# An attention block's tail: output rows loaded and halved in the last tile, x1 read back chunk by chunk

## The chip, the cores and the metric

The kernel runs on the 8 cores of one Trainium2 chip, in one launch. The metric is device time in microseconds (us) of the slowest core. All times below are us unless marked otherwise.

## What is computed

The reference applies two layers to x of shape (2, 384, 96, 96). `_gn` is a group norm over 32 groups without weights.

```
x = x + attention(_gn(x))       # layer 0
x = x + displaced_conv(_gn(x))  # layer 1
```

Layer 0 has 12 heads of 32 channels. Six of them attend inside 2x2 windows (`_hifi`), six attend from all 9216 pixels to the 2304 means of 2x2 windows (`_lofi`). Each half has its own output projection (192 x 192 and a bias), and the two halves of the channels are put side by side. Layer 1 shifts each of several channel groups by a rounded offset and convolves it with a 5x5 Gaussian whose centre is the rest of the offset; both are separable, so each channel group is two matrix products with a 96 x 96 table.

## The kernel before

Four cores work on each of the two images, two of each role. A HIGH core does the window attention, a LOW core the global one; `roles` holds the role in a register, and each engine's program branches on it. Each core then projects, adds x and convolves 96 of the 384 channels by itself; no data passes between cores. What follows is of the LOW cores, which end last.

**Global attention** (`global_attention`) runs 36 tiles: 6 heads by 6 chunks of 1536 pixels. A tile has 9 pairs of key blocks. TensorE makes scores (L1161), ScalarE their exponentials into `probs` (L1237), TensorE weighs the values with them (`weigh`, L1172). For the row sums GpSimd adds the two blocks of a pair in place with an accumulating DMA (`join`, L1285) and adds the pairs up in `prob_sum` (`add`, L1300), two pairs behind the joins. TensorE folds the sum over the partitions when the next tile is at its pair 5 (`fold`), ScalarE moves it out (`move_sum`, L1252), VectorE transposes and inverts it (`turn`, `invert`, `turn_back`, L1337 to L1348), ScalarE spreads it (L1263), and GpSimd divides (`divide`, L1308) into `o_norm`. SyncE stores `o_norm` to `attention_out` in DRAM (`save_o`, L1098). In the last tile only four pairs are joined (`LAST_ADDED`); TensorE sums the others itself. VectorE's main work, the maxima of the next tile's scores (L1363), ends in tile 34, as there is no tile 36.

Chunks 0 and 1 of the attention output (all six heads' rows of 1536 pixels) are loaded into `att_early` in tiles 32 and 33 (L1110). The block ends when SyncE has seen the last store and both early loads land.

**Output projection** (`output_projection`) works on the 6 chunks. ScalarE makes an f16 high half of a chunk (`high`, L1472), VectorE and GpSimd its low half (the f32 value less the high half; L1522, L1493). TensorE runs four units of 6 matmuls per chunk (L1510), ScalarE evicts each unit with the bias (L1485), VectorE adds it to x in `xb` (L1535), which gives x1, and takes the statistics of the second group norm (L1540). SyncE loads x and the later chunks of attention in turn (L1455, L1446), then the tables of layer 1 (`taps`), and stores x1 chunk by chunk (L1463). The weights are split into halves on ScalarE and VectorE at the start (L1474, L1518).

**Displaced convolution** (`displaced_convolution`) needs x1 in another layout: image rows on the partitions instead of channels. SyncE waits until all of x1 is stored and reads it back from DRAM into `xc` in 4 pieces of 24 channels (L1597, L1599). VectorE finishes the group statistics, then normalises piece by piece (L1684); TensorE does the first product (L1625) and the second (L1636), VectorE adds x1 (L1692), SyncE stores.

All DMAs that SyncE issues go through one queue (q1 on the page); the joins go through GpSimd's (q0).

Of the kernel before, what the change touches and what calls it, by code (L numbers as in the profile page):

```python
# [914 lines left out]
def global_attention(nc, roles, q_dram, k_dram, v_dram, m_dram, att_dram, att_early, q_ring, k_ring, v_ring, max_split, step_value):  # L915
# [16 lines left out]
    EARLY = att_early.shape[1]  # L932
# [40 lines left out]
    with ExitStack() as ctx:  # L973
# [17 lines left out]
        o_norm = sb("o_norm", [LANES, QUARTER])  # L991
# [9 lines left out]
        inv_step, early_in, part_set = sem("inv_step"), sem("early_in"), sem("part_set")  # L1001
        last_read, last_summed, last_moved = sem("last_read"), sem("last_summed"), sem("last_moved")
        maxqk_done, max_read, m_ready = sem("maxqk_done"), sem("max_read"), sem("m_ready")
        o_ready, o_saved, dve_step = sem("o_ready"), sem("o_saved"), sem("dve_step")
# [55 lines left out]
        def _(sp):  # L1060
# [38 lines left out]

            with sp.If(roles["sync"] == LOW):  # L1100
                move_max(0)
                for t in range(TILES):
                    if t > 0:
                        if t + SLOTS - 1 < TILES:
                            load_q(t + SLOTS - 1)
                    c = t - (TILES - CHUNKS) - 2
                    if 0 <= c < EARLY:

                        sp.wait_ge(o_saved, 16 * (TILES - CHUNKS + c + 1))
                        sp.dma_start(att_early[:, c, :, :], att_dram[:, c * QT:(c + 1) * QT].rearrange("(t p) n -> p t n", p=att_early.shape[0])).then_inc(early_in, 16)  # L1110
# [216 lines left out]
        def _(dve):  # L1327
# [53 lines left out]
            with dve.If(roles["vector"] == LOW):  # L1381
# [23 lines left out]
def output_projection(nc, roles, x_mine, att_dram, att_early, w_out_sb, bias, xb, x1_saved, x1_dram, x1_stats, taps_dram, taps, taps_in):  # L1405
# [6 lines left out]
    EARLY = att_early.shape[1]  # L1412
# [5 lines left out]
    PAIRS = 3  # L1418
    PIECES = TOK // STAT

    with ExitStack() as ctx:
# [5 lines left out]

        att_late = sb("att_late", [LANES, CHUNKS - EARLY, KT, TOK])
        ah, al = sb("ah", [LANES, PAIRS, KT, TOK], f16), sb("al", [LANES, PAIRS, KT, TOK], f16)
        y = sb("y", [M, YR, WIN])  # L1430
        wh, wl = sb("pwh", [LANES, KT, M], f16), sb("pwl", [LANES, KT, M], f16)
        stats = sb("x1_bn", [M, CHUNKS * PIECES * 6])
        ps = ctx.enter_context(nc.psum_tensor("proj_ps", [128, PS, 512], f32))
        w_hi_set, w_set = sem("pw_hi_set"), sem("pw_set")
        att_in, x_in = [sem(f"att_in{c}") for c in range(CHUNKS)], [sem(f"px_in{c}") for c in range(CHUNKS)]
# [4 lines left out]
        def att(c):  # L1440
            return att_early[:, c, :, :] if c < EARLY else att_late[:, c - EARLY, :, :]

        @block.sync
        def _(sp):
# [3 lines left out]
            with sp.If(roles["sync"] == HIGH):  # L1448
                for c in range(EARLY):
                    load(c)  # L1450
            with sp.If(roles["sync"] == LOW):
                for c in range(EARLY):
                    sp.sem_inc(att_in[c], 16)
# [12 lines left out]
        def _(act):  # L1466
            def high(c):
                act.wait_ge(att_in[c], 16)
                if c >= PAIRS:

                    act.wait_ge(unit_done, WN * (c - PAIRS + 1))
                nc.scalar.activation(ah[:, c % PAIRS, :, :], att(c), ACT.Identity).then_inc(high_done, 1)  # L1472

            nc.scalar.mul(wh[:, :, :], w_out_sb[:, :, :], W_UP).then_inc(w_hi_set, 1)  # L1474
            for c in range(PAIRS - 1):
                high(c)
            for c in range(CHUNKS):
                if c + PAIRS - 1 < CHUNKS:
                    high(c + PAIRS - 1)
# [9 lines left out]
        def _(pool):  # L1489
            for c in range(CHUNKS):  # L1490

                pool.wait_ge(high_done, c + 1)
                nc.gpsimd.tensor_tensor(al[:, c % PAIRS, 0, :], att(c)[:, 0, :], ah[:, c % PAIRS, 0, :], ALU.subtract).then_inc(low_done, 1)  # L1493

        @block.tensor
        def _(pe):
            pe.wait_ge(w_set, 1)
            for c in range(CHUNKS):

                pe.wait_ge(high_done, c + 1)  # L1500
                pe.wait_ge(low_done, c + 1)
                pe.wait_ge(low_done2, c + 1)
                for i in range(WN):
# [5 lines left out]
                    for m, (kt, a, b) in enumerate(terms):  # L1509
                        last = nc.tensor.matmul(ps[0:M, u % PS, 0:WIN], (wh, wl)[a][:, kt, :],  # L1510
                                                (ah, al)[b][:, c % PAIRS, kt, i * WIN:(i + 1) * WIN],
# [4 lines left out]
        def _(dve):  # L1516
            dve.wait_ge(w_hi_set, 1)
            nc.vector.scalar_tensor_tensor(wl[:, :, :].rearrange("p a b -> p (a b)"), w_out_sb[:, :, :].rearrange("p a b -> p (a b)"),  # L1518
                                           W_UP, wh[:, :, :].rearrange("p a b -> p (a b)"), ALU.mult, ALU.subtract).then_inc(w_set, 1)
            def low(c):  # L1520
                dve.wait_ge(high_done, c + 1)
                nc.vector.tensor_tensor(al[:, c % PAIRS, 1:, :], att(c)[:, 1:, :], ah[:, c % PAIRS, 1:, :], ALU.subtract).then_inc(low_done2, 1)  # L1522

            for c in range(PAIRS - 1):
                low(c)
            for c in range(CHUNKS):
                if c + PAIRS - 1 < CHUNKS:
                    low(c + PAIRS - 1)
# [16 lines left out]
def displaced_convolution(nc, x1_dram, x1_saved, x1_saves, to_groups, eye, x1_stats, taps, taps_in, out):  # L1545
# [5 lines left out]
    C = x1_dram.shape[0]  # L1551
    S, P = taps.shape[0], taps.shape[2]
    NG = to_groups.shape[1]
# [6 lines left out]
    with ExitStack() as ctx:  # L1560
# [6 lines left out]
        xc = sb("xc", [S, N, CH, S])  # L1567
# [3 lines left out]
        conv_norm = sb("conv_norm", [S, 2, NG])  # L1571
        to_g = sb("to_g96", [C, NG])
        eye_sb = sb("eye_sb", [NG, NG])
        ones = sb("ones_g", [NG, S])
        mean_sq = sb("mean_sq1", [C, 2])
        square = sb("square1", [C, 1])
        group = sb("group1", [NG, 2])
        root, newton = sb("root1", [NG, 1]), sb("newton1", [NG, 1])
        diag = sb("diag", [NG, 2, NG])
        mid_ps = ctx.enter_context(nc.psum_tensor("mid_ps", [128, 2, 2, 512], f32))  # L1580
        out_ps = ctx.enter_context(nc.psum_tensor("conv_ps", [128, 2, 2, 512], f32))
        c_in, c_norm, first_done, mid_done = [sem(f"c_in{n}") for n in range(N)], sem("c_norm"), sem("first_done"), sem("mid_done")
        second_done, res_done, c_out = sem("second_done"), sem("res_done"), sem("c_out")
        const_in, step, to_act, from_act = sem("t_in"), sem("t_step"), sem("t_to_act"), sem("t_from_act")
# [237 lines left out]
```

## Time and profile before

| | |
|---|---|
| median of 3 runs | 1763.3 (1761.94 to 1765.47) |
| the profiled execution's own time | 1762.14 |
| its span, on core 6, the slowest | 1760.2 |
| spans of the LOW cores 0, 2, 4, 6 | 1754.4, 1757.1, 1757.2, 1760.2 |
| spans of the HIGH cores 1, 3, 5, 7 | 580.0, 580.8, 580.5, 578.9 |
| busy, share of core 6's span | PE 90%, DVE 82%, POOL 79%, ACT 67% |

The profile is one execution. Its span runs from the first to the last instruction of a core, 1.9 less than that execution's own time. PE is TensorE, DVE VectorE, ACT ScalarE, POOL GpSimd, SP SyncE; SPq is SyncE's DMA-issuing queue. Busy shares are means over the whole span, most of which is the attention loop; the places of the change lie in its last 160 us and are read from the trace.

### The profile page before, as it was taken

What the parts mean: (1) busy time and instruction counts of PE and PEld (TensorE: products, weight loads), DVE (VectorE), ACT (ScalarE), POOL (GpSimd) and SP (SyncE); (2) the same over time, 40 slices, a digit from 0 to 9 for tenths busy, and PEclk for the clock granted to TensorE, in tenths of its full rate; (3) what the DMA queues carried; (4) which work ended last, traced back from release to release, by engine and by line L of the source; (5) the groups of instructions that cost most, each with busy time, mean ns of one, the idle gap of its engine ahead of it and who ended that gap; (6) DMA issues with size and microseconds to landing.
All of it is one profiled execution on the core that took longest, in us unless ns stands there. A gap on an engine that the chain in (4) does not pass through costs nothing. (4 is left out here: it accounts for less than half of the span.)

```text
span 1760.2 us, 28640 instructions; the slowest of 8 cores (578.9 to 1760.2 us)
## 1 busy us (share of the span) xinstructions
PE 1586.5 (90%) x10806; PEld 628.2 (36%) x10806; DVE 1441.0 (82%) x2129; ACT 1182.3 (67%) x2226; POOL 1392.8 (79%) x702
## 2 busy tenths in 40 slices
PE   0199799999999999999999999999999999998568
PEld 0055432333333333333333333333333333332248
DVE  7678787998889889888888988889889888970194
ACT  1288365777777777777777777777777777767442
POOL 3156246889998999999999899999899999889430
PEclk9999898999999999999999999999999999999778
DMA  9656357989999999999999999999999999999486
GB/s 288 242 155 206 87 119 161 185 180 191 198 198 204 199 200 198 197 199 201 202 198 199 207 197 194 200 201 204 199 202 203 195 196 199 207 200 191 100 238 148
DMA packets 113291, 338.43 MB, mean 192 GB/s; under 512 B 51226, under 2 KB 58746, under 8 KB 112026
## 3 DMA queue, kind: packets, MB, share of 16 engines
q0 software_dynamic: 45936, 250.89, 71.9%
q1 hardware_dynamic: 66986, 84.74, 16.7%
q8 instruction: 88, 1.44, 0.3%
q10 hardware_dynamic: 224, 0.88, 0.1%
q14 instruction: 57, 0.47, 0.1%
HBM read 57.80 MB, written 25.88 MB: 48 GB/s over the span
## 5 line engine op out<-in xcount | busy, mean ns | idle before, releaser
L1363 DVE TENSOR_REDUCE part_max<-max_ps 128x1 f32<-128x512 f32 x1575 | 1149.9, 789 | 146.0 <-PE max_ps L1148 145.8
L1237 ACT ACTIVATE probs<-score_ps 128x512 f32<-128x512 f32 x1944 | 1001.4, 607 | 336.8 <-PE score_ps L1161 329.0
L1300 POOL TENSOR_TENSOR prob_sum<-prob_sum,probs 128x1536 f32<-128x1536 f32 x247 | 999.4, 4046 | 6.3 <-DMA probs<-probs 6.1
L1161 PE MATMUL score_ps<-q_ring,k_ring 98*128 98x512 f16 x1944 | 648.8, 384 | 17.8 <-DMA q_ring<-maxima 6.2
L1148 PE MATMUL max_ps<-k_ring,q_ring 96*128 96x512 f16 (+1 forms) x2100 | 619.8, 360 | 18.7 <-DVE max_split L1378 7.3
L1172 PE MATMUL out_ps<-probs,v_ring 128*32 128x384 f32 x5184 | 488.1, 494 | 0.0
L1285 POOL DMA_DIRECT2D probs<-probs x319 | 421.2, 1336 | 84.3 <-PE out_ps L1172 73.6
L1161 PEld LDWEIGHTS score_ps<-q_ring,k_ring 98*128 98x128 f16 x1944 | 187.2, 97 | 512.3 <-ACT probs L1237 324.1
L1148 PEld LDWEIGHTS max_ps<-k_ring,q_ring 96*128 96x128 f16 x2100 | 201.5, 97 | 187.6 <-DVE max_split L1378 23.5
L1172 PEld LDWEIGHTS out_ps<-probs,v_ring 128*32 128x32 f32 x5184 | 135.8, 109 | 217.9 <-issue 145.0
L1300 POOL TENSOR_TENSOR prob_sum<-probs 128x1536 f32<-128x1536 f32 x36 | 126.4, 3511 | 49.2 <-issue 45.7
L1308 POOL TENSOR_TENSOR o_norm<-out_sb,recip 128x384 f32<-128x384 f32 x36 | 58.4, 1621 | 13.0 <-DVE recip L1348 13.0
L724 PE MATMUL lring_ps<-lxh,wh 128*96 128x512 f16 x108 | 42.0, 389 | 20.1 <-ACT lxh L791 16.3
L1337 DVE STREAM_TRANSPOSE sum_t<-sum_sb 128x384 f32<-128x384 f32 x36 | 20.4, 567 | 44.7 <-ACT sum_sb L1252 33.6
L261 PE MATMUL g_ps<-mean_sq,to_g 128*32 128x2 f32 x6 | 0.4, 191 | 61.7 <-DVE mean_sq L216 61.7
L1252 ACT ACTIVATE sum_sb<-score_ps 128x384 f32<-128x384 f32 x35 | 17.2, 490 | 56.1 <-PE score_ps L1180 56.1
L829 POOL TENSOR_TENSOR pool<-pool,lxn 128x384 f32<-128x384 f32 x30 | 49.5, 1649 | 2.4
L829 POOL TENSOR_TENSOR pool<-lxn 128x384 f32<-128x384 f32 x15 | 14.9, 996 | 45.5 <-DVE pl L858 45.5
L853 DVE TENSOR_TENSOR lxl<-lxn,lxh 128x1536 f16<-128x1536 f32 x18 | 35.3, 1967 | 16.2 <-ACT lxh L791 16.2
L724 PE MATMUL lring_ps<-lxl,wh 128*96 128x512 f16 x108 | 41.9, 388 | 0.0
L724 PE MATMUL lring_ps<-lxh,wl 128*96 128x512 f16 x108 | 41.8, 387 | 0.0
L1510 PE MATMUL proj_ps<-ah,pwh 96*96 96x384 f16 x48 | 19.0, 397 | 25.0 <-POOL al L1493 18.4
(153 smaller groups left out, 850.9 us busy)
## 6 DMA issues: line engine op xcount, KB each, us to landing
probs<-probs POOLq DMA_DIRECT2D x319, 768.0 KB, 8.3
x_ring<-x SPq DMA_DIRECT2D x18, 768.0 KB, 7.3
pieces<-x SPq DMA_DIRECT2D x8, 1536.0 KB, 24.0
q_ring<-q_parts SPq DMA_DIRECT2D x96, 96.0 KB, 6.2
q_parts<-q_st SPq DMA_DIRECT2D x24, 288.0 KB, 3.2
attention_out<-o_norm SPq DMA_DIRECT2D x36, 192.0 KB
att_late<-attention_out SPq DMA_DIRECT2D x4, 1152.0 KB, 19.5
xb<-x_mine SPq DMA_DIRECT2D x6, 576.0 KB, 21.4
```

Source lines behind the costliest of these rows:

```text
L724: last = nc.tensor.matmul(ring_ps[0:M, bank, 0:width], (wh, wl)[a][:, ct, col + mt * M:col + (mt + 1) * M], moving, start=m == 0, stop=m = ...
L829: nc.gpsimd.tensor_tensor(pool4[:, ct, :], first, view[:, i], ALU.add).then_inc(summed, 1)
L853: nc.vector.tensor_tensor(xl[:, s % 2, ct, :], xn[:, ct, :], xh[:, s % 2, ct, :], ALU.subtract).then_inc(xl_done, 1)
L1148: last = nc.tensor.matmul(max_ps[:, b, to:to + n], q_ring[0:3 * D, t % SLOTS, qb * LANES:(qb + 1) * LANES], k_ring[0:3 * D, t // CHUNKS % ...
L1161: nc.tensor.matmul(score_ps[:, n % SCORE_BANKS, :], k_ring[0:3 * D + 2, t // CHUNKS % 2, kb * LANES:(kb + 1) * LANES], q_ring[0:3 * D + 2, ...
L1172: last = nc.tensor.matmul(out_ps[quarter * D:(quarter + 1) * D, 0:QUARTER], v_ring[:, t // CHUNKS % 2, kb * D:(kb + 1) * D], slot(t, kb)[: ...
L1237: nc.scalar.activation(probs[:, kb % RING, at:at + BANK], score_ps[:, n % SCORE_BANKS, :], ACT.Exp, scale=SCALE).then_inc(drained, 1)
L1285: pool.dma_start(slot(t, 2 * pair), slot(t, 2 * pair + 1), accum_op=ALU.add).then_inc(paired[turn % 3], 16)
L1300: nc.gpsimd.tensor_tensor(whole, first, slot(t, 2 * pair), ALU.add).then_inc(adds_done, 1)
L1308: nc.gpsimd.tensor_tensor(o_norm[:, :], out_sb[:, t % 2, :], recip[:, :], ALU.mult).then_inc(o_ready, 1)
L1337: nc.vector.transpose(sum_t[:, :, :].rearrange("p a b -> p (a b)"), sum_sb[:, :]).then_inc(inv_step, 1)
L1363: nc.vector.tensor_reduce(out, src, AX.X, ALU.max).then_inc(last_read if ends_tile(g) else max_read, 1)
```

## The change

- `att_early` and `att_late` are replaced by `att_ring` of three chunks. The loads of chunks 0 and 1 move from tiles 32 and 33 to behind the store of tile 33. Chunk 2 follows when four pairs of tile 35 are weighed, chunk 3 when chunk 0 is halved, chunk 4 when chunk 1 is halved and tile 34 is stored. Chunk 5 is loaded in the projection, when chunk 2 is halved and all of attention is stored.
- VectorE makes the halves of the weights and of chunks 0 and 1 in the last tile (`output_weights`, `early_halves`).
- The attention block no longer waits for the last store.
- The halves of the later chunks are shared out anew: VectorE makes the second row block of the low half for chunks 2, 3 and 5, GpSimd the first, and both for chunk 4.
- `xc` becomes a view of `att_ring`. x1 is read back by SyncE inside the projection's loop, a chunk (16 image rows of 96 channels) at a time: chunks 0 to 3 together when chunk 3 is stored and all halves are made, then 4, then 5, each when its store has landed. The convolution waits for all six.

The diff, cut to what the text speaks of:

```diff
+def early_halves(nc, dve, c, att_ring, early_h, early_l, att_in, high_made, halves_made):
+    dve.wait_ge(att_in, 16)
+    for kt in range(KT):
+        nc.vector.tensor_copy(early_h[:, c, kt, :], att_ring[:, c, kt, :]).then_inc(high_made, 1)
+    for kt in range(KT):
+        dve.wait_ge(high_made, KT * c + kt + 1)
+        nc.vector.tensor_tensor(early_l[:, c, kt, :], att_ring[:, c, kt, :], early_h[:, c, kt, :], ALU.subtract).then_inc(halves_made, 1)
...
# global_attention, SyncE
-                    c = t - (TILES - CHUNKS) - 2
-                    if 0 <= c < EARLY:
-                        sp.wait_ge(o_saved, 16 * (TILES - CHUNKS + c + 1))
-                        sp.dma_start(att_early[:, c, :, :], att_dram[...]).then_inc(early_in, 16)
...
-                    if t > 0:
+                    if 0 < t < TILES - 1:
                         save_o(t - 1)
+                for c in range(HALVED):
+                    load_att(c)
+                sp.wait_ge(pv_done, PAIRS * (TILES - 1) + LAST_ADDED)
+                load_att(HALVED)
+                sp.wait_ge(halves_made, KT)
+                load_att(HALVED + 1)
+                save_o(TILES - 2)
+                sp.wait_ge(halves_made, KT * HALVED)
+                load_att(HALVED + 2)
                 save_o(TILES - 1)
-                sp.wait_ge(o_saved, 16 * TILES)
-                sp.wait_ge(early_in, 16 * EARLY)
...
# global_attention, VectorE
+                        if t == TILES - 1 and pair == 0:
+                            output_weights(nc, dve, w_out_sb, pwh, pwl, pw_made)
+                            for c in range(HALVED):
+                                early_halves(nc, dve, c, att_ring, early_h, early_l, att_in[c], high_made, halves_made)
...
# output_projection, SyncE
             for c in range(CHUNKS):
                 sp.dma_start(xb[:, c, :], x_mine[:, c * TOK:(c + 1) * TOK]).then_inc(x_in[c], 16)
-                if c + EARLY < CHUNKS:
-                    load(c + EARLY)
+            with sp.If(roles["sync"] == LOW):
+                sp.wait_ge(o_saved, 16 * o_saves)
+            sp.wait_ge(low_done, pool_lows(HALVED))
+            sp.wait_ge(low_done2, lows_by[HALVED])
+            load(CHUNKS - 1)
...
             for c in range(CHUNKS):
                 sp.wait_ge(added, WN * (c + 1))
                 sp.dma_start(x1_dram[:, c * TOK:(c + 1) * TOK], xb[:, c, :]).then_inc(x1_saved, 16)
+                if c == BACK_FROM:
+                    sp.wait_ge(high_done, CHUNKS - HALVED)
+                    sp.wait_ge(low_done, pool_lows(CHUNKS - 1))
+                    sp.wait_ge(low_done2, len(BY_DVE))
+                if c >= BACK_FROM:
+                    sp.wait_ge(x1_saved, 16 * (c + 1))
+                    for back in range(c + 1) if c == BACK_FROM else (c,):
+                        rows = xc[back * ROWS:(back + 1) * ROWS, :, :, :].rearrange("y n c x -> y (n c) x")
+                        sp.dma_start(rows, x1_dram[:, back * TOK:(back + 1) * TOK].rearrange("c (y x) -> y c x", x=IMW)).then_inc(xc_in, 16)
...
# output_projection, ScalarE (RING is 3)
-                if c + PAIRS - 1 < CHUNKS:
-                    high(c + PAIRS - 1)
+                if c + RING < CHUNKS:
+                    high(c + RING)
...
# output_projection, VectorE (DVE_LOWS is {0: 3, 3: 5})
+            low(HALVED)
             for c in range(CHUNKS):
-                if c + PAIRS - 1 < CHUNKS:
-                    low(c + PAIRS - 1)
...
+                if c in DVE_LOWS:
+                    low(DVE_LOWS[c])
...
# displaced_convolution
-            sp.wait_ge(x1_saved, 16 * x1_saves)
-            sp.dma_start(xc[:, 0, :, :], image(x1_dram, 0)).then_inc(c_in[0], 16)
-            for n in range(1, N):
-                sp.dma_start(xc[:, n, :, :], image(x1_dram, n)).then_inc(c_in[n], 16)
...
-                dve.wait_ge(c_in[n], 16)
+                if n == 0:
+                    dve.wait_ge(xc_in, 16 * xc_loads)
```

On VectorE, at the end of attention, this stood before (names: `max_split` is the last tile's maxima, `sum_t` and `recip` the row sums; three tiles' transposes follow one another, one is shown):

```order
L1378 SCALAR_TENSOR_TENSOR max_split<-max_ps,max_split 128x32
L1337 STREAM_TRANSPOSE sum_t<-sum_sb 128x384
L1341 RECIPROCAL sum_t<-sum_t 128x12
L1348 STREAM_TRANSPOSE recip<-recip_t 128x384
L1337 STREAM_TRANSPOSE sum_t<-sum_sb 128x384
```

In the changed kernel, at the same place:

```order
L1406 SCALAR_TENSOR_TENSOR max_split<-max_ps,max_split 128x32
L1365 STREAM_TRANSPOSE sum_t<-sum_sb 128x384
L1369 RECIPROCAL sum_t<-sum_t 128x12
L1376 STREAM_TRANSPOSE recip<-recip_t 128x384
L918 TENSOR_SCALAR pwh<-w_out_sb 96x192
L920 SCALAR_TENSOR_TENSOR pwl<-w_out_sb,pwh 96x192
L930 CAST early_h<-att_ring 96x1536 x2
L933 TENSOR_TENSOR early_l<-att_ring,early_h 96x1536 x2
L930 CAST early_h<-att_ring 96x1536 x2
L933 TENSOR_TENSOR early_l<-att_ring,early_h 96x1536 x2
L1365 STREAM_TRANSPOSE sum_t<-sum_sb 128x384
```

The halves stand between the transposes of tile 33 and those of tile 34.

On SyncE's queue the projection and the start of the convolution read, before (`x` here is x1 in DRAM, the same name as in the trace):

```order
L1446 DMA att_late<-attention_out 96x2x1536
L1455 DMA xb<-x_mine 96x1536 x2
L1459 DMA taps<-taps_stored 96x2304
L1463 DMA x<-xb 96x1536 x6
L1421 UNCONDITIONAL_BRANCH
L1591 UNCONDITIONAL_BRANCH
L1593 DMA to_g<-to_groups_mine 96x8
L1594 DMA eye_sb<-identity 8x8
L1597 DMA xc<-x 96x24x96
L1599 DMA xc<-x 96x24x96 x3
```

and in the changed kernel:

```order
L1498 DMA xb<-x_mine 96x1536 x6
L1499 COMPARE_AND_BRANCH
L1499 UNCONDITIONAL_BRANCH
L1489 DMA att_ring<-attention_out 96x2x1536
L1507 DMA to_g<-to_groups_mine 96x8
L1508 DMA eye_sb<-identity 8x8
L1509 DMA taps<-taps_stored 96x2304
L1513 DMA x<-xb 96x1536 x4
L1523 DMA att_ring<-x 16x96x96 x4
L1513 DMA x<-xb 96x1536
L1523 DMA att_ring<-x 16x96x96
L1513 DMA x<-xb 96x1536
```

The readbacks moved ahead of the last two stores, write 16 partitions each instead of 96, and there are six of 576 KB (four together, one between the last two stores, one behind the last) instead of four of 864 KB.

## Rows read from the trace of the kernel before

**Rows 1.** Spans and clocks of the cores: one of the four that end early.
```profile
core 7: 578.9 us, clock 0.802
```

**Rows 2.** Chain of work that ended last: start us, us, what.
```profile
1658.71 1.28 ACT L1474
...
1668.01 11.35 PE proj_ps L1510 x48
...
1708.83 3.61 DMA x<-xb
...
1712.46 6.18 DMA xc<-x
```

**Rows 3.** Waits of SyncE's queue, 1560 to 1762 us: total us, times, longest.
```profile
SPq L1100 <- DMA attention_out<-o_norm: 3.9, 1, 3.9
```

**Rows 4.** ScalarE's timeline: moves of the row sums (start us, us, what).
```profile
1466.24 0.49 ACT L1252 ACTIVATE sum_sb<-score_ps 128x384 f32<-128x384 f32 x1 [1.40 <-PE score_ps L1180]
...
1504.89 0.49 ACT L1252 ACTIVATE sum_sb<-score_ps 128x384 f32<-128x384 f32 x1 [1.40 <-PE score_ps L1180]
...
1625.75 0.49 ACT L1252 ACTIVATE sum_sb<-score_ps 128x384 f32<-128x384 f32 x1 [1.55 <-PE score_ps L1180]
```

**Rows 5.** SyncE's timeline: stores of attention, an early load.
```profile
1484.63 0.58 SPq L1098 DMA_DIRECT2D attention_out<-o_norm  x1
...
1534.84 0.32 SPq L1110 DMA_DIRECT2D att_early<-attention_out  x1
...
1607.57 0.58 SPq L1098 DMA_DIRECT2D attention_out<-o_norm  x1
```

**Rows 6.** DMA issues: KB each, us from issue to landing.
```profile
xb<-x_mine SPq DMA_DIRECT2D x1, 576.0 KB, 5.4
...
att_late<-attention_out SPq DMA_DIRECT2D x1, 1152.0 KB, 28.9
...
x<-xb SPq DMA_DIRECT2D x1, 576.0 KB, 21.8
```

**Rows 7.** Windows: the last three columns are granted clock, DMA share, GB/s.
```profile
99.00:100.00 1.00, 1.00 (x8) 0.76 (x7) 1.00 (x1) 1.00 (x2) 1.00 (x1) 1.00 0.79 187
113.00:115.00 2.00, 1.33 (x7) 0.49 (x4) 2.00 (x3) 2.00 (x4) 0.00 (x0) 1.00 1.00 409
1600.00:1620.00 20.00, 17.03 (x122) 4.67 (x114) 0.16 (x1) 16.30 (x34) 20.00 (x11) 1.00 0.90 182
1664.00:1668.00 4.00, 0.00 (x0) 0.02 (x1) 3.10 (x2) 1.68 (x1) 4.00 (x2) 0.50 1.02 238
1700.00:1704.00 4.00, 4.00 (x14) 2.60 (x13) 3.97 (x8) 2.21 (x5) 0.00 (x0) 0.50 0.98 372
1722.00:1726.00 4.00, 4.00 (x27) 4.00 (x27) 1.67 (x2) 0.80 (x2) 0.00 (x0) 0.50 1.29 231
```

**Rows 8.** ScalarE's timeline in the projection.
```profile
1691.83 2.76 ACT L1472 ACTIVATE ah<-att_late 96x3072 f16<-96x3072 f32 x1 [2.75 <-DMA att_late<-attention_out]
1694.50 1.96 ACT L1485 ACTIVATE y<-proj_ps,bias 96x384 f32<-96x384 f32 x4
```

**Rows 9.** VectorE's timeline in the projection.
```profile
1680.79 3.81 DVE L1522 TENSOR_TENSOR al<-att_late,ah 96x1536 f16<-96x1536 f32 x1
...
1706.86 1.94 DVE L1535 TENSOR_TENSOR xb<-y,xb 96x384 f32<-96x384 f32 x4
1708.84 1.88 DVE L1540 BATCH_NORM_STATS2 x_bn<-xb 96x6 f32<-96x512 f32 x3
```

**Rows 10.** SyncE's timeline early on: loads into 32 partitions each.
```profile
97.07 1.91 SPq L648 DMA_DIRECT2D q_ring<-q_st  x3
```

**Rows 11.** GpSimd's timeline in attention's last tile.
```profile
1620.62 4.15 POOL L1300 TENSOR_TENSOR prob_sum<-prob_sum,probs 128x1536 f32<-128x1536 f32 x1
```

**Rows 12.** GpSimd's timeline in the projection.
```profile
1672.47 4.67 POOL L1493 TENSOR_TENSOR al<-att_late,ah 96x1536 f16<-96x1536 f32 x1
1679.89 3.09 POOL L1493 TENSOR_TENSOR al<-att_late,ah 96x1536 f16<-96x1536 f32 x1 [2.75 <-ACT ah L1472]
```

More of the change, by code:

```diff
@@ L931, in global_attention @@
     CHUNKS = PIX // QT
-    EARLY = att_early.shape[1]
+    HALVED = early_h.shape[1]
+    KT = att_ring.shape[2]
     TILES = HEADS * CHUNKS
@@ L1402, in _, with output_projection @@
                     step(TILES - 1)
-def output_projection(nc, roles, x_mine, att_dram, att_early, w_out_sb, bias, xb, x1_saved, x1_dram, x1_stats, taps_dram, taps, taps_in):
+def output_projection(nc, roles, x_mine, att_dram, bias, xb, x1_saved, x1_dram, x1_stats, taps_dram, taps, taps_in,
+                      att_ring, early_h, early_l, att_in, high_made, halves_made, w_out_sb, pwh, pwl, pw_made, o_saved, o_saves,
+                      to_groups, eye, to_g, eye_sb, const_in, xc, xc_in):
     f32, f16 = mybir.dt.float32, mybir.dt.float16
@@ L1417, in output_projection @@
     PS = 8
-    PAIRS = 3
+    RING = HALVED + 1
     PIECES = TOK // STAT
+    BY_DVE = (2, 3, 5)
+    BACK_FROM = 3
+    ROWS = TOK // IMW
+    DVE_LOWS = {0: 3, 3: 5}
+    lows_by = [BY_DVE.index(c) + 1 if c in BY_DVE else None for c in range(CHUNKS)]
     with ExitStack() as ctx:
@@ L1440, in att, with halves, pool_lows @@
         def att(c):
-            return att_early[:, c, :, :] if c < EARLY else att_late[:, c - EARLY, :, :]
+            return att_ring[:, c % 3, :, :]
+        def halves(c):
+            return (last_h[:, :, :], last_l[:, :, :]) if c % RING == HALVED else (early_h[:, c % RING, :, :], early_l[:, c % RING, :, :])
+        def pool_lows(c):
+            return sum(1 if n in BY_DVE else 2 for n in range(HALVED, c + 1))
         @block.sync
@@ L1468, in high @@
                 act.wait_ge(att_in[c], 16)
[L1469 to L1476, printed above, removed]
+                if c >= RING:
+                    act.wait_ge(unit_done, WN * (c - RING + 1))
+                nc.scalar.activation(halves(c)[0], att(c), ACT.Identity).then_inc(high_done, 1)
+            high(HALVED)
             for c in range(CHUNKS):
-                if c + PAIRS - 1 < CHUNKS:
-                    high(c + PAIRS - 1)
+                if c + RING < CHUNKS:
+                    high(c + RING)
                 for u in range(WN * c, WN * (c + 1)):
@@ L1509, in _ @@
                     for m, (kt, a, b) in enumerate(terms):
-                        last = nc.tensor.matmul(ps[0:M, u % PS, 0:WIN], (wh, wl)[a][:, kt, :],
-                                                (ah, al)[b][:, c % PAIRS, kt, i * WIN:(i + 1) * WIN],
+                        last = nc.tensor.matmul(ps[0:M, u % PS, 0:WIN], (pwh, pwl)[a][:, kt, :],
+                                                halves(c)[b][:, kt, i * WIN:(i + 1) * WIN],
                                                 start=m == 0, stop=m == len(terms) - 1)
@@ L1516, in _ @@
         def _(dve):
-            dve.wait_ge(w_hi_set, 1)
-            nc.vector.scalar_tensor_tensor(wl[:, :, :].rearrange("p a b -> p (a b)"), w_out_sb[:, :, :].rearrange("p a b -> p (a b)"),
-                                           W_UP, wh[:, :, :].rearrange("p a b -> p (a b)"), ALU.mult, ALU.subtract).then_inc(w_set, 1)
+            with dve.If(roles["vector"] == HIGH):
+                output_weights(nc, dve, w_out_sb, pwh, pwl, pw_made)
+                for c in range(HALVED):
+                    early_halves(nc, dve, c, att_ring, early_h, early_l, att_in[c], high_made, halves_made)
             def low(c):
[L1521 to L1525, printed above, removed]
+                dve.wait_ge(high_done, c - HALVED + 1)
+                nc.vector.tensor_tensor(halves(c)[1][:, 1:, :], att(c)[:, 1:, :], halves(c)[0][:, 1:, :], ALU.subtract).then_inc(low_done2, 1)
+            low(HALVED)
             for c in range(CHUNKS):
-                if c + PAIRS - 1 < CHUNKS:
-                    low(c + PAIRS - 1)
                 dve.wait_ge(x_in[c], 16)
@@ L1764, in displaced_attention_kernel @@
         taps_in = ctx.enter_context(nc.semaphore("taps_in"))
[L1765 to L1769 removed]
+        xc_in = ctx.enter_context(nc.semaphore("xc_in"))
```

106 lines of the change are left out of this document (62 added, 44 removed).

## The prediction

> **What bounds the kernel now.** I read the spans first: the four window-attention cores are done at 579 us [rows 1], so only the four global-attention cores set the time, and core 6, the slowest, stands for them. I number its tiles 0 to 35 as the code does; the change touches tiles 32 to 35 and all that follows.
>
> The chain of waits [rows 2] gives the tail. The projection block opens at 1658.71 with ScalarE's table load, the first projection matmul runs at 1668.01, the last store of x1 is issued at 1708.83 and takes 3.61, and the first readback into `xc` is issued at 1712.46 and takes 6.18, to 1718.64. From there the convolution runs to 1760.2. It is not touched, and only the first of four readbacks stands ahead of it. So the change is worth what it moves the moment 1718.64.
>
> **Part 1, attention's last tiles.** Before, the projection opens after SyncE has seen the last attention store land: a wait of 3.9 [rows 3]. That wait goes; the block opens at about 1658.71 - 3.9 = 1654.8.
>
> Two early loads of 1152 KB leave tiles 32 and 33. The moves of the row sums show what they cost [rows 4]: an undisturbed tile is 1504.89 - 1466.24 = 38.65, and the three tiles behind 1504.89 take 120.86, which is 4.9 over 3 x 38.65. On SyncE the stores, which GpSimd releases, take 122.94 over three tiles, 7.0 too much [rows 5]; so each load holds GpSimd's joins up by some 3.5, as it moves through the same DMA engines.
>
> The same two loads now stand behind the store of tile 33. Without the old ones that store comes at 1607.57 - 7.0 = 1600.6, and GpSimd then still has the joins that the last sum of tile 34 needs. They cost again up to 2 x 3.5 = 7.0. Gain and cost cancel: I take 0. The bounds are -7.0 (the joins are through in time) and +6.3 (rival 3 below). The 8 VectorE instructions of the halves and the two of the weights stand where VectorE has nothing but tile 34's transposes behind them; those wait for 1625.75 anyway [rows 4]. I cost them at nothing; if att_ring landed late they would hold up the transposes, and with them ScalarE's spread. The third and fourth load, the store of tile 34 and the fifth load then stand one behind another on SyncE; the last store is needed only by chunk 5's load, and I cost that at nothing too.
>
> **Part 2, the projection.** Its matmuls can start at once, as chunks 0 and 1 and the weights are halved. That takes 13 us off the first matmul, but it isn't what ends last. The six loads of x are now issued first, then SyncE waits for chunk 2's halves and issues chunk 5's load. The first load of x took 5.4 to land [rows 6], 2.5 of that at 238 GB/s [rows 7] for 0.59 MB, so data starts 2.9 behind an issue at 1655.2. Six of them (3.54 MB, 14.9) end at 1673.0 and chunk 5 (1.18 MB, 5.0) lands at 1678.0, where it landed at 1662.9 + 28.9 = 1691.8 before [rows 6].
>
> ScalarE makes chunk 5's high half ahead of chunk 2's evictions: 2.76, then 1.96 for four evictions [rows 8]. So chunk 2's adds start near 1681.2. VectorE then does chunk 2 (adds 1.94, statistics 1.88), chunk 3 (the same) and chunk 5's low half, 3.81 beside GpSimd's [rows 9]: 1681.2 + 7.7 + 3.8 = 1692.7. Chunk 3's store is issued at 1687.0 and has landed by then. The work of chunks 4 and 5 adds 7.6 on VectorE, to about 1700, where it was 1708.8. By its arithmetic alone the projection would end 8 to 9 earlier.
>
> **Part 3, the readback.** `xc` now lies on att_ring, so the first four readbacks wait for the last low half, 1692.7. After that SyncE's loop is serial: store of chunk 4, wait for its landing, its readback, store of chunk 5, wait, its readback; and the convolution's first instruction waits for all six. A store issued behind loads lands behind them: the first one of x1 took 21.8 [rows 6] with the loads of x and the taps ahead of it. So the stores of chunks 4 and 5 land behind the readback ahead of them. The start-up of a readback is 6.18 [rows 2] less 0.885 MB at 231 GB/s [rows 7], 2.3. A store adds 0.59 MB at 372 GB/s, 1.6. With r for one readback of 0.59 MB, the convolution may start at 1692.7 + 2.3 + 4r + 1.6 + (2.3 + r) + 1.6 + (2.3 + r) = 1702.8 + 6r. All 6r stand on the path, where one piece of 0.885 MB did before.
>
> r is the cost that no row shows: each readback writes 16 partitions (rows of the image), where the old ones wrote 96. The windows [rows 7] give loads into 128 partitions at 409 GB/s (113 to 115), into 96 at 238 with rows of 6 KB and at 231 with rows of 384 B, and stores out of 96 at 372. So it is not the row's length that holds a load at 238, and fewer partitions go with a lower rate. The nearest row has 32: three loads of 96 KB into `q_ring`, issued from 97.07 on [rows 10], at 187 GB/s with a DMA share of 0.79 (99 to 100). At a full share that would be 237. The upper end is that the rate stays at 231: r = 2.55. The lower end is half of 187, 94 GB/s: r = 6.3. I take half of 237, 118 GB/s, because 16 is half of the 32 of the nearest row: r = 5.0.
>
> The Trainium skill, SBUF — State Buffer, section "Door 1: The DMA port swizzle", states a measured 104 GB/s for partitions 0 to 15, since they reach 4 of 16 ports. By that r would be 5.7 and the start 1736.8; its 189 GB/s for 32 partitions fits the 187 of the trace, and no run here shows 16.
>
> **Sum.** 1702.8 + 30 = 1732.8, against 1718.64: 14.2 later, with 0 from part 1. The profiled execution (1762.14, span 1760.2) becomes 1776.3. It lies 1.2 below the median of the runs shown, so the forecast is 1763.3 + 14.2 = 1777.5, in short 1777. At 94 GB/s it is 1785.
>
> **Rivals.** A measurement of this kernel can tell about 0.2%, 3.5 us, from no change.
>
> 1. The rate doesn't fall: r = 2.55, start 1718.1, time 1762.8, not slower. For it: 32 partitions at 0.79 share and 96 at full share give the same rate per busy engine. Against it: 409 falls to 238 from 128 to 96. It decides at 1702.8 + 6r = 1718.64, r = 2.64 or 223 GB/s: above that the change doesn't lose. Several us either way come from part 2's 1692.7.
>
> 2. The two loads in tile 34 cost nothing, as tile 35 joins only four pairs and the DMA share is 0.90, not 1 (1600 to 1620) [rows 7]. Then the 7.0 on GpSimd stays gained: 1770.5 with the low rate, 1755.8 with the full one.
>
> 3. VectorE's halves hold up GpSimd's sums. An add of GpSimd takes 4.15 at the place [rows 11] and fold of tile 34 waits for the last one. Beside a VectorE subtraction GpSimd's own took 4.67 instead of 3.09 [rows 12], 1.58 more. Four instructions of chunk 0 in that stretch are 6.3: 1783.5. For it: VectorE does nothing there before. Against it: GpSimd will often wait for a join anyway.
>
> **How the numbers follow.** Forecast 0.50, rival 1 0.25, rival 2 0.17, rival 3 0.08. The forecast and rival 3 are slower (0.58). Rival 1 stands 0.5 below the median with several us on both sides: 0.10 faster, 0.12 the same, 0.03 slower. Rival 2 is faster where the rate holds (0.10) and slower where it doesn't (0.07). So faster 0.20, same 0.12, slower 0.68. The range goes from 1757, which takes in rival 1 with the projection some 6 early and leaves out rival 2 at the full rate, to 1787, just above the bound of 94 GB/s. The likeliest case alone runs from 1769 to 1787.
>
> **What would show it.** Right: the four readbacks issued near 1693, each taking 4 to 6.5 at 90 to 150 GB/s with idle PE beside them, the last landing 10 us or more later than 1718.64; first projection matmul near 1655; the move of tile 34's row sum within 5 us of 1625.75. Wrong: readbacks at 200 GB/s or more, or that row sum 5 us and more away, or the readbacks issued well before 1688.

## The result and the profile after

The changed kernel takes 1792.2 us (median; 1790.01 at the least), the kernel before 1764.4 in the same session: a ratio of 1.016, 95% interval 1.0142 to 1.0178. It is slower by some 28 us, twice the 14 that were forecast. The ratios leave out the executions in which a whole die ran slower, the medians count all, and where only one or two others were left, their times stand alone.

The profiled execution took 1791.41. Core 2 ends last.

```profile
core 2: 1789.6 us, clock 0.967
```

Its chain of waits, against [rows 2] (start us, us, what):

```profile
1661.90 1.28 ACT L1532
...
1670.74 14.99 DMA att_ring<-attention_out
...
1697.31 3.83 DMA x<-xb
1701.22 0.32 SPq L1523
...
1713.45 16.36 DMA x<-xb
1729.82 0.30 SPq L1523
...
1730.17 9.27 DMA x<-xb
1739.45 8.36 DMA att_ring<-x
...
1747.91 1.68 DVE xcn L1732 x2
```

The first four readbacks are issued from 1701.22 on, the store of chunk 4 lands behind them at 1729.81, and then every transfer waits for the one ahead. The first normalise starts at 1747.91, where it started at 1718.74. Ahead of that, ScalarE's moves of the row sums, against [rows 4]:

```profile
1506.87 0.49 ACT L1280 ACTIVATE sum_sb<-score_ps 128x384 f32<-128x384 f32 x1 [1.40 <-PE score_ps L1208]
...
1545.52 0.49 ACT L1280 ACTIVATE sum_sb<-score_ps 128x384 f32<-128x384 f32 x1 [1.40 <-PE score_ps L1208]
...
1583.51 0.49 ACT L1280 ACTIVATE sum_sb<-score_ps 128x384 f32<-128x384 f32 x1 [1.11 <-PE score_ps L1208]
...
1627.59 0.49 ACT L1280 ACTIVATE sum_sb<-score_ps 128x384 f32<-128x384 f32 x1 [9.33 <-PE score_ps L1208]
...
1652.82 0.49 ACT L1286 ACTIVATE sum_sb<-max_ps 128x384 f32<-128x384 f32 x1 [1.44 <-PE max_ps L1208]
```

Tiles 32 and 33 are undisturbed now (38.65 and 37.99 apart); tile 34's sum comes 44.08 behind, with 9.33 of idle time ahead of it, and the last one 25.23 later. The last one of the kernel before:

```profile
1649.63 0.49 ACT L1258 ACTIVATE sum_sb<-max_ps 128x384 f32<-128x384 f32 x1 [1.44 <-PE max_ps L1180]
```

From there to the table load that opens the projection it is 9.08 in both kernels: 1649.63 to 1658.71 [rows 2], and 1652.82 to 1661.90. So the wait of [rows 3] is gone and nothing came of it. What SyncE waits for at the block's end besides its own stores (total us, times, longest), before and then after:

```profile
SPq L973 <- PEq L973: 0.7, 1, 0.7
```

```profile
SPq L996 <- PEq L996: 4.3, 1, 4.3
```

In the kernel before, SyncE already waited 0.7 for something else behind its own store. Without the wait for the store, it waits for that alone, 4.3.

**One yardstick for all runs.** The slowest core's move of tile 31's row sum lies ahead of what was edited, but for the old load of chunk 0 (issued at 1493.80 in the kernel before), and the interval up to it is the same with that load and without: 38.65 and 38.66. It varies from 1500.74 to 1511.09 between the profiled executions. So I compare profiles by the time from that move to the convolution's first normalise (the last row sum counts from that move too, the opening from the last row sum):

| kernel | its slowest core | last row sum | opening behind it | first normalise |
|---|---|---|---|---|
| before | 6 | 144.74 | 9.08 | 213.85 |
| after | 2 | 145.95 | 9.08 | 241.04 |
| e1_old_readback | 4 | 145.50 | 9.09 | 219.02 |
| e1b_old_readback_next_block | 2 | 144.80 | 9.09 | 213.43 |
| e4_back_behind_all | 0 | 144.18 | 9.23 | 243.55 |
| e3_64_rows_at_once | 0 | 146.82 | 9.09 | 229.20 |
| e8_rows_spread | 2 | 144.90 | 9.09 | 221.07 |
| e2b_before_32_rows | 4 | 145.96 | 9.08 | 228.58 |
| e5_divide_on_vector | 0 | 144.55 | 4.43 | 236.29 |
| f1b_divide_and_old_readback | 4 | 143.14 | 4.99 | 209.05 |
| f2b_loads_in_32_33 | 0 | 145.61 | 4.44 | 209.64 |
| f4_loads_after_joins | 6 | 139.72 | 12.73 | 214.70 |
| f5_loads_late_store_first | 2 | 141.03 | 4.48 | 208.98 |

### The profile page after: what moved, and what is told of

It is laid out like the page before. It is cut to its first block and busy times, and to the rows that moved or that the text cites. A ratio compares the mean times of both kernels' runs of the same rounds, so it can differ in the third digit from the quotient of the medians.

```text
span 1789.6 us, 28643 instructions; the slowest of 8 cores (617.8 to 1789.6 us)
## 1 busy us (share of the span) xinstructions
PE 1589.1 (89%) x10806; PEld 629.6 (35%) x10806; DVE 1458.5 (81%) x2135; ACT 1176.7 (66%) x2223; POOL 1389.0 (78%) x701
## 5 line engine op out<-in xcount | busy, mean ns | idle before, releaser
L205 DVE BATCH_NORM_STATS2 gn_stats<-pieces 128x6 f32<-128x512 f32 x54 | 32.7, 678 | 11.0 <-DMA pieces<-x 10.9
L1208 PE MATMUL score_ps<-prob_sum,ones 128*32 128x384 f32 x280 | 29.8, 498 | 9.0 <-POOL prob_sum L1328 8.9
```

The lines of the kernel that those rows point to most:

```text
L205: nc.vector.bn_stats(stats[:, ct, at:at + 6], pieces[:, n % BUFS, i * STAT:(i + 1) * STAT])\
```

## The experiments

The theory after the result: the readback into 16 partitions costs about 6.1 each instead of 5.0, and the block's end is set by something else than SyncE's wait. The rival: the loss that was not forecast lies in attention and the projection.

### The readback taken back

e1_old_readback replaces the readback in the projection's loop.

```diff
-                if c >= BACK_FROM:
-                    sp.wait_ge(x1_saved, 16 * (c + 1))
-                    ...
+            sp.wait_ge(x1_saved, 16 * CHUNKS)
+            for n in range(4):
+                sp.dma_start(xc[:, n, :, :], x1_dram[n * 24:(n + 1) * 24].rearrange(...)).then_inc(xc_in[n], 16)
```

> Against the changed kernel, x1 is read back as before: behind all six stores, in four pieces of 24 channels into 96 partitions, each normalised as it lands. All else of the change stays. Theory A (the readback into 16 partitions costs nearly all of the loss): the last add stays at 1709.5, its store lands 3.6 later, the first piece 6.2 after that, so the convolution's first normalise moves from 1747.9 to 1719.3 and the time from 1792.2 to about 1763.6, that of the kernel before. Rival B (the attention block and the projection that open later carry the part of the loss that was not forecast, 14 of 28): the time only falls by 14, to 1778.

Measured: 1772.4, ratio 1.0049 (1.0031 to 1.0067). Neither theory: 20 of the 28 came back, not 28 and not 14. SyncE's and VectorE's timelines show why:

```profile
1711.19 11.27 SPq L1519 DMA_DIRECT2D att_ring<-x  x4
```

```profile
1709.42 0.64 DVE L1602 BATCH_NORM_AGGREGATE x_stats<-x_bn 96x2 f32<-96x108 f32 x1
1722.94 0.14 DVE L1739 MEMSET ones_g<- 8x96 f32 x1 [12.88 <-PEq L1460]
```

The four issues keep SyncE in the projection's block for 11.27. VectorE waits 12.88 for that block's end and only then starts the group statistics. I had put the old readback in a place where it hadn't stood. e1b_old_readback_next_block issues the same four DMAs in the convolution's block:

> As the run with the old readback (four pieces of 24 channels into 96 partitions behind all stores), but issued in the convolution's block, as before the change, not at the end of the projection's. Theory A (what was left in that run, 16 us from the first readback's issue to the first normalise where 6.3 stood before, is SyncE's 11.3 of issuing four readbacks, which holds the projection's block open, and the group statistics behind it): the first normalise comes 6.3 behind the first issue, so the time falls by 9 to 10 against that run's 1772.4, to 1763, about that of the kernel before. Rival B (the readback itself is slower on this layout): 16 from issue to normalise again, 1772.

Two executions took 1760.12 and 1760.39. In its chain the readback's landing and nothing else stands ahead of the first normalise:

```profile
1703.17 3.61 DMA x<-xb
...
1706.79 9.21 DMA att_ring<-x
```

On this core it took 9.21, on the other three 6.6 to 6.9 from issue to normalise. By the yardstick 27.2 were lost and 27.6 are back. Theory A holds: with the readback of before, all else of the change, taken together, costs nothing that shows on the cores that end last.

### Early or late

e4_back_behind_all sets `BACK_FROM` to 5.

> Against the changed kernel, all six readbacks into 16 partitions are issued together when the last store has landed. Theory A (the whole 6r stand on the path in either case, an early start of four saves only one start-up and the stores' share): last add 1709.5, landing 3.6 later, then 2.3 + 6 x 6.1 = 38.9, so the convolution starts at 1752.0 instead of 1747.9, time 1796. Rival B (the early start hides four readbacks beside the projection's arithmetic): it starts four r later, 24, time 1816.

Measured: 1796.4, ratio 1.0202 (1.016 to 1.0244); 2.5 more than the changed kernel on the yardstick. Theory A: issuing four of six readbacks ahead of the last stores hides almost nothing, as the projection's own work ends 8 behind the first issue. All six run here with nothing beside them for most of the time (the last three columns are granted clock, DMA share, GB/s):

```profile
1725.00:1735.00 10.00, 0.00 (x0) 0.00 (x0) 0.00 (x0) 0.00 (x0) 0.00 (x0) 0.50 1.38 93
```

A window of the changed kernel in which its first four readbacks move, with all compute engines idle:

```profile
1715.00:1725.00 10.00, 0.00 (x0) 0.00 (x0) 0.00 (x0) 0.00 (x0) 0.00 (x0) 0.50 1.37 94
```

### What sets the rate

Three patterns with the same bytes and the same rows of 384 bytes. e3_64_rows_at_once reads chunks 0 to 3 back by one DMA:

```diff
-                    for back in range(c + 1) if c == BACK_FROM else (c,):
-                        rows = xc[back * ROWS:(back + 1) * ROWS, :, :, :].rearrange(...)
+                    first = 0 if c == BACK_FROM else c
+                    rows = xc[first * ROWS:(c + 1) * ROWS, :, :, :].rearrange(...)
```

> Against the changed kernel, chunks 0 to 3 are read back by one DMA into 64 partitions, not by four into 16 each; the other two stay. Theory A (the number of partitions that a DMA writes sets its rate): 32 partitions had 187 GB/s in the kernel before and 16 have 92, so 64 should have at least 187, 2.36 MB take 12.6 or less plus 2.3 of start-up, where the four took from 1701.2 to about 1727.5 with their share; the convolution starts 11 to 14 earlier and the time is 1778 to 1781. Rival B (the pattern of rows of 384 bytes, or the address range in DRAM, sets the rate, not the partitions): 92 GB/s again, no change within 1.

Measured: 1780.1, ratio 1.0088 (1.0061 to 1.0115). By the time it is theory A, but 64 partitions run at 166, not at the 187 or more that I wrote:

```profile
1712.00:1716.00 4.00, 0.00 (x0) 0.00 (x0) 0.64 (x1) 0.00 (x0) 0.00 (x0) 0.50 1.33 166
```

e2b_before_32_rows puts three readbacks of 32 partitions into the kernel before, in place of its four pieces:

```diff
-            sp.dma_start(xc[:, 0, :, :], image(x1_dram, 0)).then_inc(c_in[0], 16)
-            ...
+            for b in range(3):
+                rows = xc[b * 32:(b + 1) * 32, :, :, :].rearrange("y n c x -> y (n c) x")
+                sp.dma_start(rows, x1_dram[:, ...].rearrange(...)).then_inc(c_in[0], 16)
```

> The kernel before with x1 read back by three DMAs into 32 partitions each, behind all stores, in place of four into 96; the convolution waits for all three. The rate of this pattern alone is measured: 16 partitions had 92 GB/s and 64 had 167 in the runs so far. Theory A (the rate follows the ways into SBUF that the partitions reach, and 64 in a row reach no more than 32): about 167 again, 3.54 MB in 21.2 plus 2.3, so the convolution starts 17.3 later than before, 1781. Rival B (the rate goes with the number of partitions, between the two): about 115 to 130, 30 plus 2.3, 26 later, 1790.

Measured: 1776.4, ratio 1.009 (1.0058 to 1.0123). Rival B falls. The rate is above theory A's 167 too: three neighbouring DMAs of 32 partitions run at 205, more than one of 64.

```profile
1718.00:1720.00 2.00, 0.00 (x0) 0.00 (x0) 0.00 (x0) 0.00 (x0) 0.00 (x0) 0.50 1.35 205
```

So 16 neighbours have 93, 32 have 205, 64 have 166 and 96 have 231 [rows 7]. That isn't in proportion to their number. e8_rows_spread keeps the 16, and moves them apart:

```diff
-                        rows = xc[back * ROWS:(back + 1) * ROWS, :, :, :].rearrange("y n c x -> y (n c) x")
+                        rows = xc[back::CHUNKS, :, :, :].rearrange("y n c x -> y (n c) x")
```

> Against the changed kernel, each readback writes 16 partitions again, but every sixth one (c, c+6, ... c+90) and not 16 in a row; the bytes, the rows of 384 bytes and the order stay. The image's rows are permuted by it, so the convolution's values are changed. Theory A (where the 16 partitions lie sets the rate: neighbours share the same few ways into SBUF): near the 231 GB/s of the readback into 96 partitions, r = 2.55, so 6 x 3.5 = 21 earlier, 1771. Rival B (the number of partitions, 16, or the bytes per partition set the rate): 90 to 94 GB/s again, 1792.

One execution took 1771.7, 20.0 less on the yardstick. Theory A. The image's rows land in another order, so the values are not the reference's; rows, bytes and order of the transfers are the same. SyncE's timeline, and the rates from 1695 to 1730 in 40 slices:

```profile
1699.26 7.68 SPq L1523 DMA_DIRECT2D att_ring<-x  x4
...
1716.29 0.56 SPq L1523 DMA_DIRECT2D att_ring<-x  x1
...
1723.01 0.56 SPq L1523 DMA_DIRECT2D att_ring<-x  x1
```

```profile
GB/s 0 260 225 190 9 0 69 211 251 162 163 173 176 179 204 179 167 168 170 171 168 226 400 133 0 9 153 252 253 316 344 21 0 62 251 252 108 1 0 0
```

The last readback runs at 251 and 252, and while the first four stand in the queue together they mostly run at 162 to 179, not at 93. The changed kernel's last readback is alone in the queue as well, and slow all the same:

```profile
1742.00:1745.00 3.00, 0.50 (x2) 0.39 (x2) 1.35 (x8) 0.16 (x1) 0.00 (x0) 0.50 1.35 88
```

From the first issue to the first normalise it is 29.2 instead of 46.7. So what holds the changed kernel's readbacks is which partitions they write, not how many, and not the rows of 384 bytes or their place in DRAM, which are the same. The Trainium skill, SBUF — State Buffer, section "Door 1: The DMA port swizzle", has a cause that fits: bits of the partition number pick one of 16 ports, 16 neighbours reach 4 of them, and 64 no more than 32. The runs agree in kind, as 16 neighbours are slow and 64 gain nothing over 32. The Trainium skill's 104 and 189 GB/s for 16 and 32 partitions are 93 and 205 here.

### The block's end

e5_divide_on_vector gives the last tile's division to VectorE.

```diff
 # GpSimd
                 divide(TILES - 2)
-                divide(TILES - 1)
 # VectorE, behind turn_back(TILES - 1)
+                dve.wait_ge(inv_step, INV * TILES)
+                dve.wait_ge(out_moved, TILES)
+                dve.wait_ge(o_saved, 16 * (TILES - 1))
+                nc.vector.tensor_tensor(o_norm[:, :], out_sb[:, (TILES - 1) % 2, :], recip[:, :], ALU.mult).then_inc(o_ready, 1)
```

> Against the changed kernel, the last tile's division into o_norm is VectorE's, so GpSimd's last instruction in attention is the division of tile 34, which ends at 1649.0. Theory A (the attention block is held open by GpSimd's own finish, which comes 5.2 after its last instruction): GpSimd is through at 1654.2, before SyncE has issued the last store (1657.0), and the projection opens at about 1657.4 instead of 1661.9; the time falls by 4 to 4.5, to 1788. Rival B (the 4.9 between SyncE's last issue and the opening are the price of any block's end): the block opens 4.9 behind the last store's issue again, 1661.9, and the time stays within 1.

Measured: 1789.7, ratio to the kernel before 1.0162 (1.0132 to 1.0193); that is no clear difference from 1792.2 as a time, since the spread of attention's start is as large. The profile is clear. ScalarE's timeline:

```profile
1651.81 0.49 ACT L1286 ACTIVATE sum_sb<-max_ps 128x384 f32<-128x384 f32 x1 [1.44 <-PE max_ps L1208]
...
1656.24 1.28 ACT L1535 ACT_TABLE_LOAD   x1 [2.51 <-PEq L996]
```

The opening comes 4.43 behind the last row sum on this core and 4.4 to 4.5 on the other three, where it was 9.08 on three and 9.50 on the fourth: 4.65 gained, theory A. The trace's records of GpSimd's own finish at the block's end (DRAIN) fit it:

```
kernel, core                start us    us      its last division ends
before, 6                    1652.21   6.26     1653.23
after, 2                     1655.39   6.26     1656.42
e5_divide_on_vector, 0       1645.26   9.58     1649.61
```

It ends 5.23 to 5.24 behind GpSimd's last instruction each time, at 1658.47, 1661.65 and 1654.84. In the first two the projection opens 0.24 and 0.25 behind it. In the third it opens 1.40 behind, so GpSimd's finish doesn't decide any more.

### Together, and attention's tail

f1b_divide_and_old_readback joins e1b's and e5's edits.

> The changed kernel with the old readback in the convolution's block and the last tile's division on VectorE. Theory A (the block's end is 4.2 earlier without GpSimd's finish, the halves made early let the projection issue its first readback 4 earlier behind its opening, and attention's tail is 1.5 longer): 4.2 + 4 - 1.5 = 6.7 faster than before, 1757. Rival B (the earlier opening is taken back by the loads of x and of chunk 5, which the queue moves one behind another at the same rate): between 1760 and 1764.

Measured: 1759.9, ratio 0.9975 (0.9954 to 0.9997): the only kernel here whose interval lies below the kernel before, if barely, by about 4 us and not the 6.7 of theory A. Its chain shows where the rest went:

```profile
1653.68 1.28 ACT L1525
...
1662.51 17.79 DMA att_ring<-attention_out
...
1707.70 6.80 DMA att_ring<-x
```

Chunk 5's load takes 17.79 where it took 14.99: the block opens earlier, but chunk 4's load is still moving (1654 to 1658 at 252 GB/s), so the loads of x, and chunk 5's behind them, start later behind the opening. e5, which opens as early, has 17.98. This is rival B for 2.8 of it.

Two runs ask what the early loads cost attention, both on top of f1b. f2b_loads_in_32_33 puts them back into tiles 32 and 33 and leaves VectorE's halves where the change has them.

```diff
+                    if 0 <= t - (TILES - CHUNKS) - 2 < HALVED:
+                        load_att(t - (TILES - CHUNKS) - 2)
...
-                for c in range(HALVED):
-                    load_att(c)
```

> The run with VectorE's division and the old readback in the convolution's block, and the loads of chunks 0 and 1 back in tiles 32 and 33; VectorE's halves stay where the change puts them, in tile 34's time. Read from the moves of the row sums (tile 31's to tile 34's and to the last one): the changed kernel has 38.66, 37.99, 43.5 and then 25, the kernel before 40.2, 42.7, 37.2 and 23.9. Theory A (the loads hold GpSimd's joins up, wherever they stand): 40.2, 42.7, 37 to 38 and 24, 144 to the last one; within 1.5 of that run's time, 1758 to 1760. Rival B (VectorE's halves hold up GpSimd's sums in tile 34, rival 3 of the prediction): tile 34 takes 41 to 43 beside the 5 lost in 32 and 33, 148 in all, 1763.

```profile
1511.09 0.49 ACT L1280 ACTIVATE sum_sb<-score_ps 128x384 f32<-128x384 f32 x1 [1.40 <-PE score_ps L1208]
...
1551.78 0.49 ACT L1280 ACTIVATE sum_sb<-score_ps 128x384 f32<-128x384 f32 x1 [3.43 <-PE score_ps L1208]
...
1593.88 0.49 ACT L1280 ACTIVATE sum_sb<-score_ps 128x384 f32<-128x384 f32 x1 [3.90 <-PE score_ps L1208]
...
1632.82 0.49 ACT L1280 ACTIVATE sum_sb<-score_ps 128x384 f32<-128x384 f32 x1 [2.46 <-PE score_ps L1208]
```

The sums are 40.69, 42.10 and 38.94 apart; over the four cores tile 34 takes 37.8 to 38.9, against 36.5 to 38.0 in the kernel before. So the two loads cost some 6 to 8 in tiles 32 and 33 here (38.65 and 37.99 without them) and 5.4 to 7.4 in the kernel before, as they cost some 6 in tile 34 of the changed kernel, and VectorE's halves cost some 1. The time was 1762.9, ratio 0.9991 (0.9972 to 1.001), with tile 31's row sum 5.5 later on its slowest core; on the yardstick it is within 0.6 of f1b.

f4_loads_after_joins waits with the loads until the first pair of tile 35 is weighed, and halves on VectorE behind tile 34's `turn_back`.

```diff
+                sp.wait_ge(pv_done, PAIRS * (TILES - 1) + 1)
                 for c in range(HALVED):
                     load_att(c)
...
 # VectorE, behind the loop's last turn_back
+                for c in range(HALVED):
+                    early_halves(nc, dve, c, att_ring, early_h, early_l, att_in[c], high_made, halves_made)
```

> The run with VectorE's division and the old readback in the convolution's block, and the loads of chunks 0 and 1 issued only when the first pair of tile 35 is weighed, when tile 34's joins have landed; their halves on VectorE stand behind tile 34's transposes. Theory A (tile 34 loses 5.5 because its last joins land late behind the loads; tile 35 joins four pairs only and has some 9 to spare before the last sum): 38.66, 37.99, 38, 24, that is 138.7 to the last row sum instead of 145; 5 faster than that run, 1754 to 1755. Rival B (the loads cost tile 35's joins as much as they cost tile 34's, or the halves come too late for the projection): no gain, 1758 to 1762.

Its time was 1766.2, ratio 1.001 (0.9994 to 1.0025). Theory A is right up to the last row sum, 139.72 behind tile 31's. Then VectorE and SyncE lose it:

```profile
1641.60 7.51 DVE L933 TENSOR_TENSOR early_l<-att_ring,early_h 96x1536 f16<-96x1536 f32 x2
1649.04 1.81 DVE L930 CAST early_h<-att_ring 96x1536 f16<-96x1536 f32 x2
1650.77 3.42 DVE L933 TENSOR_TENSOR early_l<-att_ring,early_h 96x1536 f16<-96x1536 f32 x2
1654.11 0.56 DVE L1365 STREAM_TRANSPOSE sum_t<-sum_sb 128x384 f32<-128x384 f32 x1
...
1658.17 0.56 DVE L1438 TENSOR_TENSOR o_norm<-out_sb,recip 128x384 f32<-128x384 f32 x1 [2.07 <-DMA attention_out<-o_norm]
```

The halves stand ahead of the last transposes until 1654.11, where the sum was there at 1647.8, and tile 34's store, queued on SyncE behind the wait for halves, holds the division until 1658.17. f5_loads_late_store_first mends both: SyncE stores tile 34 ahead of its wait for chunk 0's halves, and chunk 1 is halved in the projection, whose third load is then chunk 4's.

> As the run with the loads behind tile 34's joins, but SyncE's store of tile 34 is issued ahead of the wait for chunk 0's halves, and chunk 1 is halved at the start of the projection, with chunk 4's load behind the first two loads of x. In that run the last row sum came 140.4 behind tile 31's, 4 to 5 early, but VectorE's halves held tile 34's store and the last tile's transposes up, so the block opened 12 to 13 behind the last row sum instead of 4.5. Theory A (these two waits are all that took the gain back): 140 to the last row sum, 5.5 from there to the opening, and the projection's length as before or 1 longer: 1756, 7 to 8 under the kernel before. Rival B (the projection waits for chunk 1's halves and for the later loads): what is won at the opening is lost by the first readback, 1760 or more.

Measured: 1760.7, ratio 0.9996 (0.9983 to 1.0009). The attention part came as expected (141.03 and 4.48), but the first readback is issued 56.7 behind the opening, against 54.0 in f1b: rival B. With two loads of attention in the projection's queue and not one, chunk 5 reaches ScalarE 29.3 behind the opening:

```profile
1649.54 1.28 ACT L1527 ACT_TABLE_LOAD   x1 [2.56 <-PEq L996]
...
1678.87 2.76 ACT L1527 ACTIVATE last_h<-att_ring 96x3072 f16<-96x3072 f32 x1 [10.39 <-DMA att_ring<-attention_out]
```

## Why the prediction was wrong, and where it was right

The sign and the main mechanism were right: six readbacks one behind another, paid almost in full. The size was half. From tile 31's row sum to the first normalise the change cost 27.2, 13.0 over the forecast, in four terms:

| term | forecast | measured | difference |
|---|---|---|---|
| attention to the last row sum | 0 | 145.95 - 144.74 | +1.2 |
| from there to the opening | -3.9 | 0 | +3.9 |
| opening to the first readback's issue | 1692.7 - 1654.8 = 37.9 | 1701.22 - 1661.90 = 39.3 | +1.4 |
| from there to the first normalise | 1732.8 - 1692.7 = 40.1 | 1747.91 - 1701.22 = 46.7 | +6.6 |

- **The step that failed outright** is the sentence "That wait goes; the block opens at about 1658.71 - 3.9". The block opened 9.08 behind the last row sum, as before. A wait that ends last was taken for the only one. GpSimd's finish lay 0.24 ahead of the opening already, and the row of SyncE's other wait, 0.7, stood in the profile of before. I didn't price what would be late next (e5).
- **The term that was mis-sized** is r. 46.7 = 10.1 + 6r gives 6.1, near the 6.3 of the bound at 94 GB/s, not 5.0. The slip was to scale the 187 of [rows 7] up by its DMA share of 0.79. A share isn't headroom: these readbacks run at 94 with a share of 1.37. Half of the 187 as it stood comes near, by luck: that row is a copy within SBUF (`q_st` to `q_ring`), not a load, and loads from DRAM into 32 partitions ran at 205 (e2b), half of which is over 93. The 104 GB/s cited from the Trainium skill, SBUF — State Buffer, section "Door 1: The DMA port swizzle", would have given a start of 1736.8, nearer than mine; the runs show 93.
- **Part 1's zero** was near: 6.4 came back in tiles 32 and 33, and tile 34 paid 6.3. GpSimd's timeline has the reason for the 6.3, tile 34's last sum, which waits for its join. What part 1 left out is the last interval, 1.35 longer (25.23 instead of 23.88), in which GpSimd waits for tile 35's joins too. VectorE's halves held tile 34's transposes up (its sum was moved by 1628.08, the first transpose starts at 1632.57), and as forecast that cost nothing, since the division waits for GpSimd's sums until 1647.95.

```profile
1621.05 4.91 POOL L1328 TENSOR_TENSOR prob_sum<-prob_sum,probs 128x1536 f32<-128x1536 f32 x1 [5.59 <-DMA probs<-probs]
```

- **Part 2's 37.9** came near by luck, with two terms that miss in opposite ways: chunk 2's adds took 4.42, not 1.94, and chunk 5's low half 1.74, not 3.81, against [rows 9]. That half was done at 1700.85, and chunk 3's store, taken to have landed by then, landed at 1701.14.

```profile
1689.08 4.42 DVE L1597 TENSOR_TENSOR xb<-y,xb 96x384 f32<-96x384 f32 x4 [1.66 <-ACT y L1543]
...
1699.11 1.74 DVE L1587 TENSOR_TENSOR last_l<-att_ring,last_h 96x1536 f16<-96x1536 f32 x1
```

- **Rival 1** (the rate holds) falls by the windows. Its 231 would have needed other partitions: with them spread, the single readbacks reach 250. **Rival 2** (the loads cost nothing) falls: tile 34 takes 44.08 with them, 37.8 to 38.9 with the halves and without the loads (f2b), and 37.9 on f4's slowest core with neither. **Rival 3** (VectorE's halves cost 6.3) is some 1 by f2b; by its own sum its 1783.5 should have been 1783.8.

## What to carry to other kernels

Price a DMA by the partitions that it writes before its bytes: here 16 neighbouring partitions ran at some 90 GB/s where 16 spread ones ran at 162 to 252. The pieces of 24 channels, which write 96 partitions each, lost nothing (e1b), so a transfer that must be cut is better cut along the free dimension. Before a wait at a block's end is costed as a gain, look for the engine that arrives next. The loads beside the accumulating DMAs cost about the same in tiles 32 and 33 as in tile 34; only a place with slack behind it (tile 35, in f4 and f5) helped, and everything queued behind the moved instruction has to be followed there.

## What the runs showed that I had not expected

- GpSimd's finish at the end of attention, a block in which it issued DMAs, comes 5.23 to 5.24 behind its last instruction, in three kernels. At the end of the projection, in which it issued none, it comes 0.07 behind, before the change and after. Whether the DMAs are the cause was not tried.
- One DMA into 64 partitions (166 GB/s) is slower than DMAs into 32 one behind another (205), and 16 spread partitions have mostly 162 to 179 with four DMAs in the queue, 250 with one. Why the queue lowers it stays open.
- The weights' low half, 0.35 on VectorE in the projection before, takes 9.62 beside GpSimd's sums (1596.49, three GpSimd instructions long). It hid behind the wait for the loads here.
- The slowest core's attention reaches tile 31's sum anywhere between 1500.74 and 1511.09 over the thirteen profiles. What sets that was not looked into, and it is larger than most of the gains above.
